# A GNN stack with four layers: other PSUM banks and other places for the last round, and normalisation put first in ScalarE's queue

## Chip, cores and metric

The kernel runs on one core of a Trainium2 chip. The metric is the device time of one execution in microseconds (us), as the median of several runs. Engines are named as in the profile: PE is TensorE, DVE is VectorE, ACT is ScalarE, POOL is GpSimd, SP is SyncE, whose queue issues all DMAs.

## The reference

64 graphs of 128 nodes with 128 features go through four layers, each on the normalised input and with a residual. The helper `_gru_cell` is the usual gated cell with gates r, z and n. The core of it, cut:

```python
def _L0_gnn_ref(x, adj, mask, weight, w_ih, w_hh, b_ih, b_hh):
    A = (adj != 0).astype(x.dtype)
    h = x
    for l in range(weight.shape[0]):                      # 5 steps
        m = jnp.einsum('bnd,de->bne', h, weight[l])
        agg = jnp.einsum('bij,bid->bjd', A, m)
        h = _gru_cell(agg, h, w_ih, w_hh, b_ih, b_hh)
    return h * mask[..., None]
def _L1_gnn_ref(x, adj, theta, W_h, W_t, b_t):
    norm = ((sum(abs(adj), -1) + 1e-06) ** (-0.5))[..., None]
    f_hom = jnp.einsum('bnd,de->bne', x, theta) * norm
    f_hom = jnp.einsum('bnm,bmd->bnd', adj, f_hom) * norm
    f_het = jnp.einsum('bnd,de->bne', x, W_h)
    gate = jax.nn.sigmoid(jnp.einsum('bnd,de->bne', x, W_t) + b_t)
    return jax.nn.elu(gate * f_hom + (1.0 - gate) * f_het)
...   # _L2: two graph convolutions (128 -> 256 -> 128) on 5 groups of the first 25 nodes, summed into them
...   # _L3: relu(A_norm @ (H @ W.T + b) * mask), A_norm = dis * (A + I) * dis
h = jnp.maximum(_layernorm(x, axis=-1), 0.0)
x = x + _L0_gnn_ref(h, adj, nodemask, ...)
h = jnp.maximum(_layernorm(x, axis=-1), 0.0)
x = x + _L1_gnn_ref(h, adj, ...)
h = jnp.maximum(_layernorm(x, axis=-1), 0.0)
x = x + _L2_gnn_ref(h, adj, ...)
h = jnp.maximum(_layernorm(x, axis=-1), 0.0)
x = x + _L3_gnn_ref(h, adj, nodemask, ...)
```

## The kernel before, in words

The 64 graphs are worked in four **rounds** of 16, each round in four **quads** of four graphs; a [128, 512] tile holds a quad. The first layer is a recurrence of five steps on four quads, so 20 **steps** a round and 80 in all (n in the code). Each step issues on PE three state products (L405 to L407 with `h_hi`, `h_lo`), three message products (L405 to L407 with `g_hi`, `g_lo`), a transpose of h (L391) and an aggregation (L400); ACT and DVE compute the gates, in the order ACT L886, L876, L891, L893, L880, L897 and DVE L1337, L1340, L1330, L1326, L1314, L1318.

The later layers of round r run **beside** the steps of round r + 1, and those of the last round after the last step, in what is called the tail here. The order is fixed by a table at the top of the file: each step has two **half steps** (slots), an even one (before the message products on PE, before L891 on ACT) and an odd one (after the step's own work), and each job has a place, such as `TURN1 = 0` or `NORM1 = -2`, counted in half steps from the end of the round's own steps. `due(slot, lead, at)` gives the jobs of a half step; quads follow each other two half steps apart. Every engine runs its own list, in order, and `beside(slot)` on each engine calls the jobs in a fixed sequence. So an instruction that waits holds everything behind it on its engine.

The jobs that matter here, by half step. Second layer of the reference (prefix l1 in the code): `turn_out` L451 turns h back into the bank H_BANK, `residual` L1167 and L1024 add it and take statistics, `mean_variance` L1032, `power` on POOL (L922 to L927) gives scale and shift, `norm_relu` L700 writes `xn` in two halves of two graphs (`NORM1`, `NORM1 + 1`), `turn_and_sum` L463 and L471 (TURN1), ACT reads both into `hT` L738 and `sT` L742, `l1_linear` L485 to L497, ACT reads `gate_th` L749 and `hetS` L751, DVE `diff` L1181, `gated` L1189, `mix` L1192, ACT `neg` L756 and `ex` L760, DVE L1199 and L1201. Third layer (prefix l2): a small DMA brings the first 25 nodes into `xz`, these are normalised and turned (L511), and nine tiles pass through support L524, hidden L535, support2 L547 and conv2 L558; the sum is turned back at L569 and added at L1236. Fourth layer (prefix l3): `NORM3` L700, TURN3 L580 read into `hT` at L818, `l3_linear` L585 and L587 read into `y` at L825, `l3_aggregate` L600, DVE L1247 and L1252, then the store.

There are eight PSUM banks, each [128, 512]. TG, R_BANK, Z_BANK, I_BANK and H_BANK are the recurrence's; the later layers have A_BANK (turned tile, het, support, third linear), B_BANK (sum, hom, hidden, last aggregation) and C_BANK (gate, support2), and borrow H_BANK. `sT`, `gate_th` and `hetS` are one tile each; `hT`, `y`, `mix`, `sup1`, `hid` are double.

In ACT's `beside` the reads of PSUM (`hT`, `sT`, `gate_th`, `hetS`, `y`) stand ahead of `norm_relu`. The first half of `norm_relu` waits for POOL's shift.

## Time and profile before

| | us |
|---|---|
| median of 3 runs | 786.41 |
| lowest, highest | 785.37, 789.0 |
| the profiled execution | 786.07 |
| span of its profile | 784.3 |
| PE busy | 695.3 (89%) |
| DVE busy | 600.0 (77%) |
| ACT busy | 522.0 (67%) |
| POOL busy | 298.9 (38%) |
| mean granted TensorE clock | 0.956 |

The span is the time from the first to the last instruction of the profiled execution; 1.8 us of its own time lie outside it. Busy shares are means over stages with different limits. The last DVE result of the recurrence (the 80th L1318) ends at 690.8 us, so the tail is 93.5 us long, 12% of the span.

### The profile page before, as it was taken

How to read it: one execution, taken by the hardware profiler on the slowest of the kernel's cores; microseconds unless marked ns; L12 is line 12 of the kernel's file. 1: busy time of each engine (PE TensorE's matmuls, PEld its weight loads, DVE VectorE, ACT ScalarE, POOL GpSimd, SP SyncE). 2: the span in 40 equal slices, each digit the busy share in tenths (PEclk: the TensorE clock that was granted, in tenths of full speed). 3: DMA queues.
4: the chain of work that ended last, by engine and by line, in shares of the span. 5: the costliest groups of instructions: out<-in, count | busy, mean ns of one | idle time of the engine just before them, and what ended most of it. 6: DMA issues, size and time to landing. Idle time of an engine off the chain costs nothing.

```text
span 784.3 us, 12362 instructions
## 1 busy us (share of the span) xinstructions
PE 695.3 (89%) x4091; PEld 586.6 (75%) x4091; DVE 600.0 (77%) x1461; ACT 522.0 (67%) x1083; POOL 298.9 (38%) x423
## 2 busy tenths in 40 slices
PE   3899799999999988989999989989999989966865
PEld 3777588788878777878878777878878767765644
DVE  4698997888978966988978966988976967865143
ACT  5566577577778767578768767578776567565433
POOL 4212524553344245363344244373322245342220
PEclk9899999999999999999999999999999999978569
DMA  6610021000000012200000020200000000200001
GB/s 152 163 30 1 2 56 43 14 1 6 5 1 1 27 31 68 81 15 3 10 1 1 7 51 28 61 21 4 9 1 1 1 1 28 67 15 10 2 1 55
DMA packets 47624, 21.08 MB, mean 27 GB/s; under 512 B 9033, under 2 KB 47561, under 8 KB 47561
## 3 DMA queue, kind: packets, MB, share of 16 engines
q1 hardware_dynamic: 47560, 20.29, 9.5%
q8 instruction: 34, 0.56, 0.3%
...
## 4 chain that ended last, share of the span: by engine, by line
PE 42%; DVE 31%; ACT 12%; POOL 9%; issue 5%; DMA 1%; DVEq 0%; SPq 0%; POOLq 0%; ACTq 0%
PE bank L405 6%; PE bank L406 6%; PE bank L407 6%; PE bank L400 5%; DVE zd L1314 4%; DVE hd L1326 4%; DVE h L1318 4%; DVE rh L1337 3%; DVE bank L1340 3%; POOL rstd L925 3%; ACT bank L897 2%; ACT xn L700 2%; PE bank L535 2%; PE bank L600 2%; POOL h_lo L941 2%
## 5 line engine op out<-in xcount | busy, mean ns | idle before, releaser
L941 POOL TENSOR_TENSOR h_lo<-h,h_hi 128x512 fp32r<-128x512 f32 x64 | 81.9, 1280 | 334.0 <-DVE h_hi L1321 334.0
L405 PE MATMUL bank<-h_hi,whh_hi 128*128 128x512 f32 x240 | 107.8, 449 | 13.3 <-DVE rh L1337 12.7
L1337 DVE SCALAR_TENSOR_TENSOR rh<-bank,rh 128x512 f32<-128x512 f32 x80 | 54.9, 687 | 66.8 <-ACT bank L891 66.8
L405 PE MATMUL bank<-g_hi,wc_hi 128*128 128x512 f32 x240 | 103.5, 431 | 0.7 <-DVE h L1318 0.3
L407 PE MATMUL bank<-h_lo,whh_hi 128*128 128x512 f32 x240 | 97.2, 405 | 0.0
L406 PE MATMUL bank<-h_hi,whh_lo 128*128 128x512 f32 x240 | 96.9, 404 | 0.0
L407 PE MATMUL bank<-g_lo,wc_hi 128*128 128x512 f32 x240 | 94.8, 395 | 0.0
L406 PE MATMUL bank<-g_hi,wc_lo 128*128 128x512 f32 x240 | 94.8, 395 | 0.0
L400 PEld LDWEIGHTS bank<-edge,hn 128*128 128x128 f32 x640 | 84.5, 193 | 9.8 <-DVE edge L1040 2.6
L700 ACT ACTIVATE xn<-x_res,shift,rstd 128x128 f32<-128x128 f32 x128 | 55.8, 485 | 49.4 <-POOL shift L927 49.3
L400 PE MATMUL bank<-edge,hn 128*128 128x128 f32 x640 | 85.2, 276 | 2.2 <-DVE edge L1040 2.2
L880 ACT ACTIVATE g_hi<-bank 128x512 fp32r<-128x512 f32 x80 | 47.7, 596 | 50.3 <-PE bank L400 50.2
L897 ACT ACTIVATE bank<-bank,bih 128x512 f32<-128x512 f32 x80 | 52.8, 660 | 30.2 <-DVE bank L1340 29.7
L1330 DVE TENSOR_TENSOR g_lo<-bank,g_hi 128x512 fp32r<-128x512 f32 x80 | 55.0, 688 | 21.7 <-ACT g_hi L880 21.4
L876 ACT ACTIVATE hn<-bank 128x512 f32<-128x512 f32 x80 | 47.7, 596 | 34.8 <-PE bank L391 34.6
L405 PEld LDWEIGHTS bank<-h_hi,whh_hi 128*128 128x128 f32 x240 | 46.4, 193 | 29.5 <-DVE rh L1337 20.9
L925 POOL TENSOR_TENSOR rstd<-var_eps,neg_half 128x4 f32<-128x4 f32 (+1 forms) x64 | 62.6, 979 | 5.0
L1314 DVE SCALAR_TENSOR_TENSOR zd<-gz,hd 128x512 f32<-128x512 f32 x80 | 56.4, 706 | 2.8
L891 ACT ACTIVATE bank<-bank,brz 128x512 f32<-128x512 f32 x80 | 52.2, 653 | 9.5 <-PE bank L407 6.5
L1340 DVE SCALAR_TENSOR_TENSOR bank<-rh,bank 128x512 f32<-128x512 f32 x80 | 55.7, 696 | 2.8
L922 POOL TENSOR_TENSOR var_eps<-mv,eps_ln 128x4 f32<-128x4 f32 (+1 forms) x64 | 22.0, 344 | 92.1 <-DVE mv L1032 75.3
L1318 DVE SCALAR_TENSOR_TENSOR h<-zd,bank 128x512 f32<-128x512 f32 x80 | 55.0, 687 | 2.7
...
## 6 DMA issues: line engine op xcount, KB each, us to landing
...
rows<-in_adj SPq DMA_DIRECT2D x32, 0.6 KB
```

The source lines that it names most:

```text
L400: last = nc.tensor.matmul(TG[:, j * 128:(j + 1) * 128], hn[:, j, :], edge[:, q * QUAD + j, :], start=True, stop=True)
L405: nc.tensor.matmul(dst[:], w_hi, m_hi, start=start, stop=False)
L406: nc.tensor.matmul(dst[:], w_lo, m_hi, start=False, stop=False)
L407: return nc.tensor.matmul(dst[:], w_hi, m_lo, start=False, stop=stop)
L700: last = nc.scalar.activation(dst[:, b, :], src[:, b, :], ACT.Relu, bias=shift[i][:, b:b + 1], scale=rstd[i][:, b:b + 1])
L897: nc.scalar.activation(I_BANK[:], I_BANK[:], ACT.Tanh, bias=bih[:, 2:3]).then_inc(sem["n_ready"], 1)
L925: nc.gpsimd.tensor_tensor(rstd[i][0:p, c], var_eps[i][0:p, c], neg_half[0:p, c], ALU.pow).then_inc(sem[f"ln{L}_pow"], 1)
L941: nc.gpsimd.tensor_tensor(h_lo[q][:], h[q][:], h_hi[q][:].bitcast(f32), ALU.subtract).then_inc(sem["h_lo_new"], 1)
L1314: nc.vector.scalar_tensor_tensor(zd[:], gz[n % 2][:], 1.0, hd[:], ALU.add, ALU.mult).then_inc(sem["zd_ready"], 1)
L1318: nc.vector.scalar_tensor_tensor(h[q][:], zd[:], 0.5, I_BANK[:], ALU.mult, ALU.add).then_inc(sem["h_new"], 1)
L1337: nc.vector.scalar_tensor_tensor(rh[:], R_BANK[:], 1.0, rh[:], ALU.add, ALU.mult).then_inc(sem["rh_ready"], 1)
L1340: nc.vector.scalar_tensor_tensor(I_BANK[:], rh[:], 0.5, I_BANK[:], ALU.mult, ALU.add).then_inc(sem["pre_ready"], 1)
```

## The change

It has three parts.

1. **Banks and buffers.** For the last round only, `spare(r, u, first, second)` gives every other quad or tile a bank of the recurrence: R_BANK beside A_BANK, Z_BANK beside B_BANK, I_BANK beside C_BANK, TG beside H_BANK. The waits before a write then look two units back instead of one (`held`). In the last round the fourth layer's linear goes to C_BANK or I_BANK instead of A_BANK. `sT`, `gate_th` and `hetS` become double tiles, in all rounds.
2. **Places of the last round.** A second table, `LAST`, gives the places of the last round, one quad or one tile a half step instead of every second one, and both halves of a normalisation in the same half step. The tail has 15 steps instead of 19.
3. **Order within a half step, in every round.** In ACT's `beside` the calls of `norm_relu` for NORM1 and NORM3 stand first, ahead of all reads of PSUM. In DVE's `beside` `residual` and `mean_variance` stand ahead of `l1_difference`. In DVE's half steps after the last step `l1_gate` stands ahead of `l1_difference`, and `l3_finish` ahead of `l3_scale`.

The diff, cut to the tables, the rule for places, two of the jobs on PE and the two lists whose order changes; every other job has its bank replaced by `spare(...)` and its place by the last table in the same manner:

```diff
@@ -27,6 +27,13 @@
 CONV2 = [at + 3 + (at + 3) % 2 for at in SUPPORT]
 BACK, AGGR3, NORM3, TURN3, LINEAR3, AGGREGATE3, FINISH3 = 24, 25, 26, 28, 29, 30, 31
 SCALE_LAST = 12
+
+LAST = dict(TURN_OUT=[-4, -2, -1, 0], STATS1=[-4, -2, -1, 0], AGGR1=[-3, -1, 0, 1], NORM1=[-2, 0, 1, 2], TURN1=[0, 1, 2, 3],
+            LINEAR1=[1, 2, 3, 4], GATE1=[2, 3, 4, 5], EXP1=[2, 3, 4, 5], FINISH1=[3, 4, 5, 6], STATS2=[5, 6, 7, 8],
+            NORM2=[6, 7, 8, 9], TURN2=[7, 8, 9, 10], PACK_EARLY=[9], PACK_LATE=[11],
+            SUPPORT=[8, 9, 10, 11, 12, 13, 14, 15, 16], BACK=[20, 21, 22, 23], AGGR3=[21, 22, 23, 24], NORM3=[22, 23, 24, 25],
+            TURN3=[23, 24, 25, 26], LINEAR3=[24, 25, 26, 27], AGGREGATE3=[25, 26, 27, 28], FINISH3=[26, 27, 28, 29],
+            SCALE_LAST=[5, 6, 7, 8], LAST_NORMS=[44])
 
 TURN_ADJ, DEGREES_ABS, DEGREES, GROUP_DEGREES, GROUP_BLOCKS, TURN_BLOCKS = 22, 12, 17, 20, 22, (27, 29)
 DEGREE_NORMS, ADD_IDENTITY, MASK_ROUND, LAST_NORMS, BIAS_ROWS = 26, 31, 34, 38, 24
...
 
-        sT, gate_th, hetS, diff, gated, neg, ex = (sb(n, [128, 512]) for n in
-                                                   ("sT", "gate_th", "hetS", "diff", "gated", "neg", "ex"))
+        diff, gated, neg, ex = (sb(n, [128, 512]) for n in ("diff", "gated", "neg", "ex"))
+        sT, gate_th, hetS = ([sb(f"{n}{i}", [128, 512]) for i in range(2)] for n in ("sT", "gate_th", "hetS"))
         mix = [sb(f"mix{i}", [128, 512]) for i in range(2)]
...
-        def due(slot, lead, at, pace=2, units=QUADS):
+        def due(slot, lead, at, pace=2, units=QUADS, last=None):
 
             found = []
             for r in range(1 if lead < 0 else 0, ROUNDS):
-                u, rest = divmod(slot - SLOTS * (r + lead) - at, pace)
+                here = slot - SLOTS * (r + lead)
+                if last and r == ROUNDS - 1:
+                    found += [(r, u) for u, place in enumerate(LAST[last]) if place == here]
+                    continue
+                u, rest = divmod(here - at, pace)
                 if rest == 0 and 0 <= u < units:
                     found.append((r, u))
             return found
...
 
-        LAST_SLOT = SLOTS * ROUNDS + FINISH3 + 2 * (QUADS - 1)
+        LAST_SLOT = SLOTS * ROUNDS + LAST["FINISH3"][-1]
         TAIL_STEPS = LAST_SLOT // 2 + 1 - ALL
+
+        def spare(r, u, first, second):
+
+            return (first, second)[u % 2] if r == ROUNDS - 1 else first
+
+        def held(r, u):
+
+            return 2 if r == ROUNDS - 1 else 1
 
         def tile_in(k):
...
 
             def turn_out(r, q):
                 pe.wait_ge(sem["h_new"], r * STEPS + STEPS - QUADS + q + 1)
+                dst = TG if r == ROUNDS - 1 and q == 2 else H_BANK
                 if q:
-                    pe.wait_ge(sem["l1_x"], r * QUADS + q)
+                    pe.wait_ge(sem["l1_x"], r * QUADS + (q if dst is H_BANK and q < 3 else 2))
                 elif r:
                     pe.wait_ge(sem["l2_out"], r * QUADS)
-                for j in range(QUAD):
-                    last = nc.tensor.transpose(H_BANK[:, j * 128:(j + 1) * 128], h[q][:, j * 128:(j + 1) * 128], ident[:])
+                if q == 3 and r < ROUNDS - 1:
+                    pe.wait_ge(sem["l1_x"], r * QUADS + 3)
+                if dst is TG:
+                    pe.wait_ge(sem["g_lo_ready"], ALL)
+                for j in range(QUAD):
+                    last = nc.tensor.transpose(dst[:, j * 128:(j + 1) * 128], h[q][:, j * 128:(j + 1) * 128], ident[:])
                 last.then_inc(sem["l1_turned"], 1)
...
             def turn_and_sum(r, q):
 
                 u = r * QUADS + q
+                turned, total = spare(r, q, A_BANK, R_BANK), spare(r, q, B_BANK, Z_BANK)
                 pe.wait_ge(sem["ln1_xn"], u + 1)
-                if q:
-                    pe.wait_ge(sem["l1_het"], u)
+                if q >= held(r, q):
+                    pe.wait_ge(sem["l1_het"], u + 1 - held(r, q))
+                elif q:
+                    pe.wait_ge(sem["rh_ready"], ALL)
+                    pe.wait_ge(sem["z_ready"], ALL)
                 elif r:
                     pe.wait_ge(sem["l3_y"], u)
...
+                src = spare(r, q, C_BANK, I_BANK) if r == ROUNDS - 1 else A_BANK
+                nc.scalar.activation(y[q % 2][:], quad(src[:, :]), ACT.Copy).then_inc(sem["l3_y"], 1)
 
             def beside(slot):
+                for r, q in due(slot, 1, NORM1, last="NORM1"):
+                    norm_relu(1, r, q, x_res, xn, range(2))
+                for r, q in due(slot, 1, NORM1 + 1, last="NORM1"):
+                    norm_relu(1, r, q, x_res, xn, range(2, 4))
+                for r, q in due(slot, 1, NORM3, last="NORM3"):
+                    norm_relu(3, r, q, x_res, xn, range(2))
+                for r, q in due(slot, 1, NORM3 + 1, last="NORM3"):
+                    norm_relu(3, r, q, x_res, xn, range(2, 4))
                 if 1 <= slot < LAYERS:
                     folded_hi(slot)
                 if slot == LAYERS:
                     act.wait_ge(sem["dve_setup"], 1)
                     nc.scalar.activation(fexp[:], fw[:], ACT.Exp, bias=fmax[:]).then_inc(sem["fexp_done"], 1)
-                for r, q in due(slot, 1, TURN1):
+                for r, q in due(slot, 1, TURN1, last="TURN1"):
                     l1_read_turned(r, q)
-                for r, q in due(slot, 1, LINEAR1):
+                for r, q in due(slot, 1, LINEAR1, last="LINEAR1"):
                     l1_read_linear(r, q)
                 for r, k, _ in second_conv(slot)[-1:]:
...
                 for half in range(2):
-                    for r, q in due(slot, 1, NORM1 + half):
-                        norm_relu(1, r, q, x_res, xn, range(2 * half, 2 * half + 2))
-                    for r, q in due(slot, 1, NORM3 + half):
-                        norm_relu(3, r, q, x_res, xn, range(2 * half, 2 * half + 2))
                     for r, q in due(slot, -1, NORM0 + half):
                         norm_relu(0, r, q, x_in, x_in, range(2 * half, 2 * half + 2))
...
-                for r, q in due(slot, 1, LINEAR1):
+                for r, q in due(slot, 1, STATS1, last="STATS1"):
+                    residual(r, q)
+                for r, q in due(slot, 1, AGGR1, last="AGGR1"):
+                    mean_variance(1, r, q)
+                if slot > SLOTS * ROUNDS:
+                    for r, q in due(slot, 1, GATE1, last="GATE1"):
+                        l1_gate(r, q)
+                for r, q in due(slot, 1, LINEAR1, last="LINEAR1"):
                     l1_difference(r, q)
-                for r, q in due(slot, 1, STATS1):
-                    residual(r, q)
-                for r, q in due(slot, 1, AGGR1):
-                    mean_variance(1, r, q)
-                for r, q in due(slot, 1, STATS2):
+                for r, q in due(slot, 1, STATS2, last="STATS2"):
```

ACT, in rounds 2 to 4, at the place where the second layer of the round before begins (half steps 0 and 1, quad 0 read, quad 1 normalised); `bank2 <- bank2,brz` is the gate r of the step (L891), `bank5` the gate n (L897). Before:

```order
L738 ACTIVATE hT0<-bank6 128x512 [waits ln1_turned]
L742 ACTIVATE sT<-bank7 128x512 [waits l1_s]
L700 ACTIVATE xn<-x_res,shift1,rstd1 128x128 [waits ln1_rstd]
L700 ACTIVATE xn<-x_res,shift1,rstd1 128x128
L891 ACTIVATE bank2<-bank2,brz 128x512 [waits gates_r]
L893 ACTIVATE gz0<-bank3,brz 128x512 [waits gates_z]
L880 ACTIVATE g_hi<-bank0 128x512 [waits g_made]
L897 ACTIVATE bank5<-bank5,bih 128x512 [waits pre_ready]
L749 ACTIVATE gate_th<-bank1 128x512 [waits l1_gate_lin]
L751 ACTIVATE hetS<-bank6 128x512 [waits l1_het_lin]
L700 ACTIVATE xn<-x_res,shift1,rstd1 128x128 x2
L886 ACTIVATE rh<-bank4,bhh 128x512 [waits gates_h]
```

In the change:

```order
L754 ACTIVATE xn<-x_res,shift1,rstd1 128x128 [waits ln1_rstd]
L754 ACTIVATE xn<-x_res,shift1,rstd1 128x128
L792 ACTIVATE hT0<-bank6 128x512 [waits ln1_turned]
L796 ACTIVATE sT0<-bank7 128x512 [waits l1_s]
L952 ACTIVATE bank2<-bank2,brz 128x512 [waits gates_r]
L954 ACTIVATE gz0<-bank3,brz 128x512 [waits gates_z]
L941 ACTIVATE g_hi<-bank0 128x512 [waits g_made]
L958 ACTIVATE bank5<-bank5,bih 128x512 [waits pre_ready]
L754 ACTIVATE xn<-x_res,shift1,rstd1 128x128 x2
L803 ACTIVATE gate_th0<-bank1 128x512 [waits l1_gate_lin]
L805 ACTIVATE hetS0<-bank6 128x512 [waits l1_het_lin]
L947 ACTIVATE rh<-bank4,bhh 128x512 [waits gates_h]
```

The two reads `hT0` and `sT` moved behind the `xn` that waits for POOL, and `gate_th` and `hetS` behind the second half of it.

ACT, beside the last steps of the last round, where the fourth layer of round 3 is read (half steps 32 and 33, quad 2 read, quad 3 normalised). Before:

```order
L818 ACTIVATE hT0<-bank6 128x512 [waits ln3_turned]
L700 ACTIVATE xn<-x_res,shift1,rstd1 128x128 [waits ln3_rstd]
L700 ACTIVATE xn<-x_res,shift1,rstd1 128x128
L891 ACTIVATE bank2<-bank2,brz 128x512 [waits gates_r]
L893 ACTIVATE gz0<-bank3,brz 128x512 [waits gates_z]
L880 ACTIVATE g_hi<-bank0 128x512 [waits g_made]
L897 ACTIVATE bank5<-bank5,bih 128x512 [waits pre_ready]
L825 ACTIVATE y0<-bank6 128x512 [waits l3_agg,l3_lin]
L700 ACTIVATE xn<-x_res,shift1,rstd1 128x128 x2
L886 ACTIVATE rh<-bank4,bhh 128x512 [waits gates_h]
```

In the change:

```order
L754 ACTIVATE xn<-x_res,shift1,rstd1 128x128 [waits ln3_rstd]
L754 ACTIVATE xn<-x_res,shift1,rstd1 128x128
L874 ACTIVATE hT0<-bank6 128x512 [waits ln3_turned]
L952 ACTIVATE bank2<-bank2,brz 128x512 [waits gates_r]
L954 ACTIVATE gz0<-bank3,brz 128x512 [waits gates_z]
L941 ACTIVATE g_hi<-bank0 128x512 [waits g_made]
L958 ACTIVATE bank5<-bank5,bih 128x512 [waits pre_ready]
L754 ACTIVATE xn<-x_res,shift1,rstd1 128x128 x2
L882 ACTIVATE y0<-bank6 128x512 [waits l3_agg,l3_lin]
L947 ACTIVATE rh<-bank4,bhh 128x512 [waits gates_h]
```

Here `hT0` moved behind the waiting `xn`, and `y0`, which PE's next aggregation needs, behind the second half of `xn`.

PE, from the last step's end on. Before, the first linear (`bank1<-bias_rows` and after) follows the first quad's turn and sum at once:

```order
L463 MATMUL bank6<-ident,xn 128x128 [waits l3_y,ln1_xn]
L463 MATMUL bank6<-ident,xn 128x128 x3
L471 MATMUL bank7<-adjT,xn 128x128 [waits l3_scaled,adjT_scaled]
L471 MATMUL bank7<-adjT,xn 128x128 x3
L485 MATMUL bank1<-bias_rows,ones_r 128x512 [waits normT_ready,bias_rows_made,late_weights_loaded]
L488 MATMUL bank1<-wl1,hT0 128x128 [waits ln1_h]
L488 MATMUL bank1<-wl1,hT0 128x128 x3
L492 MATMUL bank6<-wl1,hT0 128x128 x4
L497 MATMUL bank7<-wl1,sT 128x128 [waits l1_s_read]
L497 MATMUL bank7<-wl1,sT 128x128 x3
L451 MATMUL bank4<-ident,h3 128x128 [waits l1_x,h_new]
```

In the change:

```order
L481 MATMUL bank4<-ident,h3 128x128 [waits l1_x,h_new]
L481 MATMUL bank4<-ident,h3 128x128 x3
L497 MATMUL bank6<-ident,xn 128x128 [waits l3_y,ln1_xn]
L497 MATMUL bank6<-ident,xn 128x128 x3
L505 MATMUL bank7<-adjT,xn 128x128 [waits l3_scaled,adjT_scaled]
L505 MATMUL bank7<-adjT,xn 128x128 x3
L497 MATMUL bank2<-ident,xn 128x128 [waits z_ready,rh_ready,ln1_xn]
L497 MATMUL bank2<-ident,xn 128x128 x3
L505 MATMUL bank3<-adjT,xn 128x128 [waits adjT_scaled]
L505 MATMUL bank3<-adjT,xn 128x128 x3
L522 MATMUL bank1<-bias_rows,ones_r 128x512 [waits normT_ready,bias_rows_made,late_weights_loaded]
L525 MATMUL bank1<-wl1,hT0 128x128 [waits ln1_h]
```

Turning h of quad 3 (`h3`, which waits for the last step's result) moved ahead of turning quad 0, and turning and summing `xn` of quad 1 (`bank2`, `bank3`) ahead of the first linear.

## Rows read from the trace of the kernel before

**Rows 1.** Busy time by stretch: us, PE PEld DVE ACT POOL busy, PEclk, DMA share, GB/s
```profile
690.00:784.30 94.30, 65.82 (x363) 54.95 (x361) 38.61 (x131) 45.06 (x112) 22.92 (x50) 0.75 0.05 14
500.00:677.00 177.00, 165.54 (x1016) 141.81 (x1015) 144.16 (x331) 121.57 (x251) 70.79 (x89) 0.99 0.05 15
```

**Rows 2.** Timeline, fourth layer of round 2: start us, us, engine, line, op [idle before <-releaser]
```profile
473.80 0.38 PEld L569 LDWEIGHTS bank<-ident,fused 128*25 128x25 f32 x4 [2.15 <-ACT rh L886]
...
484.23 0.60 ACT L818 ACTIVATE hT<-bank 128x512 f32<-128x512 f32 x1 [0.73 <-PE bank L580]
...
486.72 0.88 ACT L700 ACTIVATE xn<-x_res,shift,rstd 128x128 f32<-128x128 f32 x2 [1.89 <-POOL shift L927]
...
487.98 0.65 ACT L891 ACTIVATE bank<-bank,brz 128x512 f32<-128x512 f32 x1
...
489.47 0.19 PEld L405 LDWEIGHTS bank<-h_hi,whh_hi 128*128 128x128 f32 x1 [0.46 <-DVE rh L1337]
...
490.77 0.59 ACT L825 ACTIVATE y<-bank 128x512 f32<-128x512 f32 x1
...
491.50 1.13 PE L600 MATMUL bank<-y,adjTI 128*128 128x128 f32 x8
```

**Rows 3.** Timeline, second layer of round 1, its first two quads
```profile
341.30 0.88 ACT L700 ACTIVATE xn<-x_res,shift,rstd 128x128 f32<-128x128 f32 x2 [1.13 <-POOL shift L927]
...
342.09 0.64 ACT L891 ACTIVATE bank<-bank,brz 128x512 f32<-128x512 f32 x1
...
345.35 0.60 ACT L751 ACTIVATE hetS<-bank 128x512 f32<-128x512 f32 x1
...
347.50 1.12 DVE L1181 SCALAR_TENSOR_TENSOR diff<-bank,norm,hetS 128x128 f32<-128x128 f32 x4
...
348.76 1.13 PE L471 MATMUL bank<-adjT,xn 128*128 128x128 f32 x8
```

**Rows 4.** Timeline, the last step and the first linear of the tail
```profile
684.95 0.88 ACT L700 ACTIVATE xn<-x_res,shift,rstd 128x128 f32<-128x128 f32 x2 [4.10 <-POOL shift L927]
...
685.73 0.64 ACT L891 ACTIVATE bank<-bank,brz 128x512 f32<-128x512 f32 x1
...
690.07 0.69 DVE L1318 SCALAR_TENSOR_TENSOR h<-zd,bank 128x512 f32<-128x512 f32 x1
...
691.91 0.77 PE L485 MATMUL bank<-bias_rows,ones_r 128*128 128x512 f32 x1
...
695.23 1.06 PE L497 MATMUL bank<-wl,sT 128*128 128x128 f32 x8
```

**Rows 5.** Timeline, the tail's second layer and the start of the third
```profile
712.18 0.55 POOL L922 TENSOR_TENSOR var_eps<-mv,eps_ln 100x1 f32<-100x1 f32 x1 [5.78 <-DVE mv L1210]
...
718.61 0.68 PE L524 MATMUL bank<-w_sb,zone 128*100 128x256 f32 x2 [0.34 <-ACT zone L770]
...
723.20 0.70 DVE L1201 SCALAR_TENSOR_TENSOR x_res<-mix,x_res 128x512 f32<-128x512 f32 x1
```

**Rows 6.** Busy time in two stretches of the third layer, columns as in rows 1
```profile
730.00:732.00 2.00, 2.00 (x10) 1.88 (x10) 0.29 (x1) 0.45 (x2) 2.00 (x3) 0.50 0.00 0
...
746.00:748.00 2.00, 1.74 (x13) 1.32 (x13) 0.37 (x2) 0.86 (x3) 0.00 (x0) 1.00 0.00 0
```

**Rows 7.** Timeline, the turn back and the fourth layer in the tail
```profile
753.27 0.59 PEld L569 LDWEIGHTS bank<-ident,fused 128*25 128x25 f32 x4 [1.48 <-DVE fused L1228]
...
758.32 1.65 ACT L700 ACTIVATE xn<-x_res,shift,rstd 128x128 f32<-128x128 f32 x4 [5.57 <-POOL shift L927]
...
774.46 1.13 PE L600 MATMUL bank<-y,adjTI 128*128 128x128 f32 x8 [0.78 <-ACT y L825]
...
776.71 0.19 PEld L585 LDWEIGHTS bank<-bias_rows,ones_r 128*128 128x128 f32 x1 [0.92 <-ACT hT L818]
...
778.88 1.13 PE L600 MATMUL bank<-y,adjTI 128*128 128x128 f32 x8 [0.78 <-ACT y L825]
...
780.78 0.69 DVE L1252 SCALAR_TENSOR_TENSOR x_res<-scaled,x_res 128x512 f32<-128x512 f32 x1
```

203 lines of the change are left out of this document (115 added, 88 removed).

## Prediction, before the run

> **What bounds the kernel now.** I read the table of stretches first. In the rounds PE works 165.5 of 177.0 us; in the tail it works 65.8 of 94.3 us at a mean granted clock of 0.75 [rows 1]. So the two have different laws. In the rounds PE is close to full, and a delay on another engine costs time as soon as PE has to stop for it. In the tail no engine is full: DVE has 38.6 us, ACT 45.1 us, and the time is made by the chains from engine to engine and by PE's clock. The change touches both: its banks and places concern the tail alone, its third part (the order in ACT's and DVE's lists) every round. I then read the timeline around each moved instruction.
>
> **Part 1, the order in every round.** The first half of `norm_relu` waits for POOL's shift. Before, ACT did its reads of PSUM while that shift was being made: `hT` at 484.23, then 1.89 us idle, `xn` at 486.72, a read, and gate r at 487.98 [rows 2]. In the change `hT` stands behind `xn`. From the starts of `xn`, the next read and gate r, a half `norm_relu` holds ACT 0.78 us and a read 0.48 us [rows 2]; I use 0.8 and 0.5.
>
> Fourth layer, beside steps, once a round:
> - Half steps 28 and 29. `hT` after `xn` makes gate r, and with it the whole step's chain up to L886, 0.5 us later. PE waits for L886 there (L569, idle 2.15 us before it) [rows 2]. Cost 0.5 us.
> - Half steps 30 and 31. The same 0.5 us; PE has slack there, so nothing at once, but DVE and POOL make the shift of quad 3 some 0.4 us later.
> - Half steps 32 and 33. Gate r comes 0.5 + 0.4 = 0.9 us later. PE's R product waited for DVE's `rh` already, starting at 489.47 [rows 2], so PE stops 0.9 us more. Then `y` stands behind the second half of `xn`: it ended at 491.36, and PE's aggregation began at 491.50 [rows 2]. 0.8 us later less 0.14 us of slack is 0.7 us.
> - Sum 2.1 us a round.
>
> Second layer, once a round:
> - Half steps 0 to 2. ACT waits 1.13 us before `xn` at 341.30, with both reads done by then; gate r at 342.09 [rows 3]. Now both reads come after: gate r 1.0 us later, and so DVE's h and h_hi, behind which `diff` stands. `hetS` is later by 1.0 + 0.8 us, but ended 1.55 us before `diff`, so it adds little; `mean_variance` (0.37 us) now stands ahead of `diff`. `diff` ran from 347.50 to 348.62, and PE's sum L471, which waits for it, began at 348.76 [rows 3]. I take 1.4 us.
> - Half steps 3 and 4. The same chain, already late by that, adds nothing; the second half of `xn` comes earlier, for which PE waited about 0.3 us there, but PE waits for `diff` right behind.
> - Half steps 5 and 6. Again two reads behind `xn`, then `hetS` behind its second half: 0.7 us more at `diff`.
> - Sum 2.1 us a round.
>
> These stretches are beside three rounds of steps (later layers of rounds 1, 2, 3), so 3 × (2.1 + 2.1) = **12.6 us**. Where PE isn't full afterwards a part could be made good, and contention could change the terms: bounds 4 us (only the two places where PE has no slack at all, 0.7 and 0.7, each three times) and 16 us. That the double tiles free anything in the rounds I cost at nothing, since PE is in order and had read the single ones long before.
>
> **Part 2, the tail.** I follow the first chain by its parts, all times on the clock of the trace before.
> - The last step. ACT does four `xn` instead of two ahead of its gate r [rows 4]; four take 1.65 us, two 0.88 us [rows 7, 4]. h ends 0.8 us later, at 691.5 instead of 690.76 [rows 4].
> - The first linear. DVE then does the residual and the statistics of quad 2 before `mean_variance` of quad 1, POOL makes the shift, together an estimated 4.4 us, and ACT four `xn`, 1.65 us [rows 7]: `xn` of quad 1 is whole at 697.6. PE turns and sums quad 1 (12 matmul rows at the low clock, some 2.5 us) and only then begins the first linear: at 700.1 instead of 691.9 [rows 4]. 8 us are lost here.
> - The other quads. Quad 0's linear took 4.4 us before (691.91 to 696.29, most of it at the low clock) [rows 4]; it now ends at 704.2. Then `diff` 1.12 and the sum, some 1.0 [rows 3], and the linear, three groups of that size and a bias row, 3.0 us: quad 1 at 709.3, quad 2 at 714.4; quad 3, whose sum went in ahead, at 717.4. DVE's elementwise work of the last quads follows: x_res whole at 726.2, before at 723.9 [rows 5]. The pace is better than before, but doesn't win the 8 us back.
> - Third layer. The statistics of the first quad's zone stand behind `mix` of quad 3 on DVE: POOL starts at 722.9, not 712.18 [rows 5]. PE turns the zones of quads 0 and 1 before the first support, 728.4 instead of 718.61 [rows 5]; with all four zones turned PE can run without a stop from 734.
> - From there the two banks help. Before, the nine tiles took from 718.6 to the turn back at 753.27 [rows 5, 7], and for most of it PE ran at the low clock, 1.2 GHz: even where it was busy 2.00 of 2.00 us it had 0.50 [rows 6], because stops of about 1 us lay between. At 746 it had 1.00 [rows 6]. A tile has 12 matmuls; at ten in 2.00 us [rows 6] the nine tiles are 21.6 us, and the wider supports make it 25 us. I take 4 us of it at the low clock, the rest at 1.7 us a tile (13 matmuls in 1.74 us busy at the high one [rows 6]), with a last stretch in which the tiles drain: L569 at 752.4, before 753.27 [rows 7]. If the clock stayed low, 759.
> - Fourth layer. Before, a quad took 4.42 us (774.46 to 778.88) with PE waiting 0.78 us for `y` and 0.69 us for `hT` [rows 7]. In PE's new list the turn of a later quad lies under the wait for `hT`, but the linear and the aggregation still follow each other with `y` between, so the pace is 3.6 us. The first `xn` comes 1.5 us later (DVE does two residuals before the first `mean_variance`), and the first aggregation 2.4 us. 3 × 0.8 = 2.4 us back: from L569 to the end 30.4 us, before 31.0 us. The last L1252 ended at 781.47 [rows 7].
> - Sum of the tail: 0.9 + 0.6 = **1.5 us less**, between 9 less and 6 more.
>
> The Trainium skill, page Perfetto Trace Analysis, section Optimizing Tensor Performance, says that independent matmul groups should rotate through PSUM banks, so that ACT's and DVE's reads of one lie under the next group's matmuls. That speaks for this change; the rival "banks pay" below is what it would give here, while my sum has the reads hidden only where PE's list has other work between.
>
> The sum: 786.07 (the profiled execution) + 12.6 - 1.5 = 797.2; the median of the three runs is 0.3 us above that execution, so 797.5 us.
>
> **Rivals.**
> 1. *Banks pay, order free.* The tail's waits on reads go: four on `hT` of 0.69 and three on `y` of 0.78 (one and two of them in [rows 7]), and six tiles of the third layer run at the high clock, 1.7 instead of 2.6 us: 2.8 + 2.3 + 5.4 = 10.5 us, and in the rounds PE makes good what it stops. 776 us. For it: 94 us of tail with PE at 70%. Against: the first linear behind quad 1, and `y` with 0.14 us of slack.
> 2. *They cancel.* A tail won by some 6 us and half of the rounds' cost: 786.4 + 6 - 6 = 786 us. It decides if DVE's and POOL's work is faster or better overlapped than I follow.
> 3. *The cold tail* (slower, like the forecast). The third layer stays at 1.2 GHz, as it did at 730 [rows 6], 6 us more: 804 us.
> 4. *The places don't bite.* Every wait in the rounds is hidden and the tail is my sum: 785 us. Against it stand the rows with PE waiting for L886, `rh` and `diff`.
>
> **Chances.** Forecast (sum between 791 and 801) 0.52, rival 3 0.13, rival 2 0.13, rival 4 0.10, rival 1 0.12. 0.5% (3.9 us) is about what a measurement of this kernel can tell from no change. Faster by over that, below 782.5: rival 1 and a little of 4, 0.15. Within, up to 790.3: rivals 2 and 4, 0.22. Slower: 0.63. The range 784 to 804 leaves out rival 1 and the worst of rival 3.
>
> **What would show it.** Right: PE idle before the fourth layer's aggregation, ended by `y`, once a round; PE idle before the sum of quad 1, ended by `diff`, over 1 us, once a round; a round about 4 us longer; the first linear of the tail near 8 us after the last h; the span from the last h to the end near 92 us. Wrong: round times unchanged (then part 1 falls), or a tail under 86 us (then part 2). The clock's row in the tail's third layer tells rival 3 from the forecast.

## The result: 1% slower, and where the time went

| | before | after |
|---|---|---|
| median, us | 786.41 | 795.4 |
| lowest, highest | 785.37, 789.0 | 793.36, 795.8 |
| profiled execution; its span | 786.07; 784.3 | 795.4; 792.8 |
| start of the first h to the end of the last h | 657.6 | 670.9 |
| last h to the end (tail) | 93.5 | 88.4 |

The ratio of the times is 1.0105, with a 95% interval of 1.0081 to 1.0128: slower. It is worked out from all runs of both kernels, and is not the quotient of the two medians (1.0114). The forecast was 797.5 us, 784 to 804.

The stretches after, columns as in [rows 1]: the tail, and 177 us of the rounds that end as far ahead of the last h as there.

```profile
704.40:792.80 88.40, 57.84 (x364) 49.31 (x364) 38.16 (x129) 43.70 (x112) 23.59 (x50) 0.81 0.05 15
513.70:690.70 177.00, 161.73 (x987) 138.01 (x987) 138.72 (x319) 118.10 (x247) 66.69 (x86) 0.99 0.04 13
```

In the rounds PE works 161.7 us of 177, before 165.5 [rows 1]: the work is the same, spread over more time. In the tail PE's clock is 0.81 instead of 0.75, and the same matmuls take 57.8 us instead of 65.8. The page names the new wait of the rounds. It is row L754 of its groups, with busy us, mean ns, and the idle time before it:

```profile
L754 ACT ACTIVATE xn<-x_res,shift,rstd 128x128 f32<-128x128 f32 x128 | 55.1, 485 | 91.5 <-POOL shift L988 91.4
```

On the page of before the same `norm_relu` had 49.3 us of it. Idle time costs nothing by itself; what it costs shows in the steps. A step's length here is the distance between the starts of two h (L1318 before, L1384 after). Steps 40 to 59 stand for the three rounds (the corresponding ones of 20 to 39 and 60 to 79 grew too), and 79 is the last step. In us:

```text
step n         40    41    42    54    55    56    57    79
before       8.83 10.38 10.34  9.81  9.81 10.26  6.46  8.30
after        9.53 10.49 11.31 10.30 10.29 10.76  7.20  9.07
```

All others from 40 to 59 are the same within 0.03 us. Steps 40 to 42 lie beside the second layer, 54 to 57 beside the fourth: 1.8 and 2.2 us a round.

The fourth layer after, for [rows 2] (timeline: start us, us, engine, line, [idle before <-releaser]):

```profile
493.71 0.88 ACT L754 ACTIVATE xn<-x_res,shift,rstd 128x128 f32<-128x128 f32 x2 [3.71 <-POOL shift L988]
494.50 0.57 ACT L874 ACTIVATE hT<-bank 128x512 f32<-128x512 f32 x1
...
495.45 0.65 ACT L952 ACTIVATE bank<-bank,brz 128x512 f32<-128x512 f32 x1
...
498.25 0.87 ACT L754 ACTIVATE xn<-x_res,shift,rstd 128x128 f32<-128x128 f32 x2
499.02 0.58 ACT L882 ACTIVATE y<-bank 128x512 f32<-128x512 f32 x1
...
499.75 1.13 PE L654 MATMUL bank<-y,adjTI 128*128 128x128 f32 x8 [0.69 <-ACT y L882]
```

ACT waits 3.71 us where it waited 1.89, with `hT` ready to be read. `xn` to gate r is 1.74 us, before 1.26. And `y` stands behind the second half of `xn`, so that PE stops for it; in [rows 2] PE did not.

The second layer after, for [rows 3]:

```profile
345.28 0.88 ACT L754 ACTIVATE xn<-x_res,shift,rstd 128x128 f32<-128x128 f32 x2 [3.05 <-POOL shift L988]
346.07 0.57 ACT L792 ACTIVATE hT<-bank 128x512 f32<-128x512 f32 x1
346.54 0.58 ACT L796 ACTIVATE sT<-bank 128x512 f32<-128x512 f32 x1
347.02 0.66 ACT L952 ACTIVATE bank<-bank,brz 128x512 f32<-128x512 f32 x1
...
353.98 1.13 PE L505 MATMUL bank<-adjT,xn 128*128 128x128 f32 x8 [0.59 <-DVE diff L1243]
```

The tail after, for [rows 4], [rows 5] and [rows 7]; the last h ended at 704.36:

```profile
708.42 1.65 ACT L754 ACTIVATE xn<-x_res,shift,rstd 128x128 f32<-128x128 f32 x4 [6.23 <-POOL shift L988]
709.97 0.57 ACT L792 ACTIVATE hT<-bank 128x512 f32<-128x512 f32 x1
710.12 0.66 PE L497 MATMUL bank<-ident,xn 128*128 128x128 f32 x4 [2.03 <-ACT xn L754]
...
711.43 0.48 PE L522 MATMUL bank<-bias_rows,ones_r 128*128 128x512 f32 x1
...
716.00 1.13 PE L505 MATMUL bank<-adjT,xn 128*128 128x128 f32 x8 [0.73 <-DVE diff L1243]
...
736.72 0.40 PE L551 MATMUL bank<-ident,xz 100*128 100x100 f32 x1 [8.34 <-ACT xz L820]
...
780.84 1.13 PE L654 MATMUL bank<-y,adjTI 128*128 128x128 f32 x8 [0.78 <-ACT y L882]
...
784.31 1.13 PE L654 MATMUL bank<-y,adjTI 128*128 128x128 f32 x8 [0.78 <-ACT y L882]
```

The first linear is 7.1 us behind the last h, before 1.15. Then PE stops for 8.34 us until the first zone (1.45 before), and the third layer starts late: its first support is 35.2 us behind the last h, before 27.9. What it wins back comes after that. The clock (the number before the DMA share, with columns as in [rows 1]) reaches the high level at 750, in the middle of the nine tiles, and a quad of the fourth layer takes 3.47 us, before 4.42:

```profile
748.00:750.00 2.00, 2.00 (x11) 1.91 (x10) 0.29 (x1) 0.82 (x4) 0.00 (x0) 0.55 0.00 0
750.00:752.00 2.00, 1.82 (x14) 1.35 (x12) 0.29 (x1) 1.94 (x11) 0.00 (x0) 1.00 0.00 0
```

### The profile page after: what moved, and what is told of

Same layout as the page of the kernel before. It is cut to its first block, busy times and chain, and to the rows that moved or that the text cites. A ratio compares the mean times of both kernels' runs of the same rounds, so it can differ in the third digit from the quotient of the medians.

```text
span 792.8 us, 12383 instructions
## 1 busy us (share of the span) xinstructions
PE 686.8 (87%) x4091; PEld 580.7 (73%) x4091; DVE 598.5 (75%) x1461; ACT 517.2 (65%) x1083; POOL 295.7 (37%) x423
## 4 chain that ended last, share of the span: by engine, by line
PE 35%; DVE 33%; ACT 13%; POOL 11%; issue 5%; DMA 1%; DVEq 0%; SPq 0%; POOLq 0%; ACTq 0%
PE bank L430 6%; PE bank L432 5%; PE bank L431 5%; DVE zd L1380 5%; PE bank L425 5%; DVE hd L1392 5%; DVE h L1384 4%; POOL rstd L986 4%; DVE bank L1406 3%; DVE rh L1403 3%; ACT bank L958 3%; POOL h_lo L1002 2%; ACT xn L754 2%; DVE h_hi L1387 2%; PE bank L575 2%
## 5 line engine op out<-in xcount | busy, mean ns | idle before, releaser
L430 PE MATMUL bank<-h_hi,whh_hi 128*128 128x512 f32 x240 | 106.8, 445 | 13.3 <-DVE rh L1403 12.8
L754 ACT ACTIVATE xn<-x_res,shift,rstd 128x128 f32<-128x128 f32 x128 | 55.1, 485 | 91.5 <-POOL shift L988 91.4
L958 ACT ACTIVATE bank<-bank,bih 128x512 f32<-128x512 f32 x80 | 52.9, 661 | 29.1 <-DVE bank L1406 28.9
L937 ACT ACTIVATE hn<-bank 128x512 f32<-128x512 f32 x80 | 47.7, 596 | 31.6 <-PE bank L416 31.3
L1384 DVE SCALAR_TENSOR_TENSOR h<-zd,bank 128x512 f32<-128x512 f32 x80 | 55.0, 687 | 2.7
L954 ACT ACTIVATE gz<-bank,brz 128x512 f32<-128x512 f32 x80 | 55.0, 687 | 1.6
```

The source lines that it names most:

```text
L430: nc.tensor.matmul(dst[:], w_hi, m_hi, start=start, stop=False)
L754: last = nc.scalar.activation(dst[:, b, :], src[:, b, :], ACT.Relu, bias=shift[i][:, b:b + 1], scale=rstd[i][:, b:b + 1])
L958: nc.scalar.activation(I_BANK[:], I_BANK[:], ACT.Tanh, bias=bih[:, 2:3]).then_inc(sem["n_ready"], 1)
L1384: nc.vector.scalar_tensor_tensor(h[q][:], zd[:], 0.5, I_BANK[:], ALU.mult, ALU.add).then_inc(sem["h_new"], 1)
```

## The experiments

Two theories were tested. Of the rounds: the order of ACT's and DVE's lists costs some 4.2 us a round; the rival is that the double tiles and their waits cost it. Of the tail: PE's list (turn and sum of quad 1 ahead of the first linear) makes it late, and the places, not the banks, give the pace. All ratios are to the kernel before, with 95% intervals. The last step's length is in us; all other marks are read from the profiled executions, in us behind the end of the last h (first linear: its bias row, in e8 its first product with data; x_res q0: start of quad 0's last DVE operation of the second layer; back: the first turn back, L569 before).

```text
              last  first  x_res  first   back   end    ratio
              step  linear q0     support
before        8.30   1.15  13.54  27.85  62.51  93.51
after         9.07   7.07  22.99  35.18  59.28  88.40   1.0105
e1            9.08   7.65  24.60  36.81  61.08  90.19   0.9984
e2            8.31   1.15  14.03  28.33  59.95  91.02   1.0130
e3            9.07   7.07  23.00  35.20  59.19  88.33   1.0097
e4            9.07   7.07  23.00  35.21  59.13  88.26   1.0061
e5            9.07   7.48  28.14  40.33  64.67  95.40   1.0060
e6            9.06   3.38  18.24  30.43  54.71  83.84   0.9886
e7            8.30   7.07  24.61  36.80  61.20  91.96   0.9953
e8            9.07   4.30  18.20  30.01  64.26  96.09   1.0041
e9            9.06   3.38  15.06  29.87  53.10  81.82   0.9889
e10           8.30   1.15  12.97  27.28  58.23  89.61   0.9935
e11           9.07   3.38  19.49  31.69  54.96  85.95   0.9902
e12           8.30   3.38  15.16  27.89  54.34  85.38   0.9895
```

### e1: the order of before in the rounds

On ACT, with the same for NORM3, and on DVE `l1_difference` ahead of `residual` up to the last step:

```diff
-                for r, q in due(slot, 1, NORM1, last="NORM1"):
-                    norm_relu(1, r, q, x_res, xn, range(2))
+                if slot >= SLOTS * ROUNDS - 4:
+                    for r, q in due(slot, 1, NORM1, last="NORM1"):
+                        norm_relu(1, r, q, x_res, xn, range(2))
...
+                if slot < SLOTS * ROUNDS - 4:
+                    for r, q in due(slot, 1, NORM1, last="NORM1"):
+                        norm_relu(1, r, q, x_res, xn, range(2))
```

> The changed kernel with its places, banks and double tiles, but in the rounds the order of before: norm_relu at the end of ACT's beside, l1_difference ahead of residual and mean_variance in DVE's. Theory (the order in the rounds costs 4.2 us a round, the tail is a gain of its own): the last h about 12.5 us earlier than in the changed kernel, span from last h to end 88.4 us as there, so 795.4 - 12.5 = 783 us, some 3.5 us under the kernel before. Rival A (the double tiles and their waits cost in the rounds, the order is hidden): the last h stays within 3 us of the changed kernel's, 793 to 796 us. Rival B (the tail is faster only since POOL's and ACT's backlog was left behind in the rounds): last h early, but a tail of 93 us, 787 us.

784.84 us, 0.9984 (0.9966 to 1.0003). From the start of the first h to the start of the last it needs 657.65 us, 0.79 more than before (656.86), and 0.77 of that is the last step. So banks, double tiles and waits cost the rounds nothing; the whole 12.5 us in the trace is the order. Rival A falls. The tail is 90.2 us: rival B (93 us) falls as it was put. But it is 1.8 us longer than the changed kernel's 88.4, and these come with the clock: there PE ran at the high level from 709 on (sT and the first linear, 1.00), and here, 7.5 to 9.5 us behind the last h, at 0.50:

```profile
699.00:701.00 2.00, 2.00 (x10) 1.90 (x9) 0.00 (x0) 1.68 (x4) 1.92 (x3) 0.50 0.00 0
```

Part of rival B may stand in this. The tails of e3 and e4, which keep half of the changed order in the rounds, are as short as the changed kernel's (88.3) and have no low stretch there either; e5 and e7, with the order of before, have it. With one trace of each it stays open whether the order in the rounds brings it about.

### e2: only the changed order in the rounds

The kernel before with the same two moves, up to half step 155; banks, tiles and tail of before.

> The kernel before with the changed order in the rounds alone (norm_relu first in ACT's beside, l1_difference behind mean_variance in DVE's, both up to the last round's first place); its tail is untouched. Theory: 3 x 4.2 = 12.6 us later at the last h, tail 93.5 us as before: 786.4 + 12.6 = 799 us. Rival A (double tiles and waits cost, not the order): 786 to 788 us.

797.27 us, 1.0130 (1.0107 to 1.0153), which is 10.2 us more, 8.4 to 12.0. From the first h to the last it needs 12.8 us more than before, the changed kernel without its last step 12.5. Rival A falls again. By the medians the order alone is slower than the whole change (795.4 us), but the two intervals overlap.

One part of the expectation failed: the tail, whose lists are those of before, is 91.0 us and not 93.5. So the span grew by 10.4 us, about what the medians say. The difference lies in the third layer, with one set of banks in both kernels: from the first support to the turn back 31.6 us instead of 34.7. The same 8 us of it, some 47 to 55 us behind the last h, before and then e2:

```profile
738.00:746.00 8.00, 7.99 (x34) 6.75 (x33) 1.03 (x4) 4.16 (x17) 0.00 (x0) 0.52 0.00 0
```

```profile
751.00:759.00 8.00, 7.32 (x47) 6.12 (x45) 1.11 (x4) 5.31 (x23) 0.00 (x0) 0.89 0.01 2
```

Equal lists, and a clock of 0.52 in one trace and 0.89 in the other. Why is open; it matters for e10 below.

### e3 and e4: one layer at a time

e3 puts back the fourth layer's `norm_relu`, e4 the second layer's with DVE's order.

> The changed kernel with norm_relu of the fourth layer alone at its old place in the rounds. Theory (2.1 us a round are the fourth layer's; the steps of the two traces give 2.2): 795.4 - 6.5 = 789 us, and no idle time of PE ended by y there in the rounds. Rival (a delay in one layer uses up slack that the other then lacks, so either alone gives back little): over 792 us.

> The changed kernel with the second layer's norm_relu on ACT and l1_difference on DVE at their old places in the rounds, the fourth layer's norm_relu first. Theory (2.1 us a round by my sum, 1.8 to 2.2 by the steps of the two traces): 795.4 - 6 = 789.5 us. Rival as for the fourth layer: over 792 us. The gains of the two alone should add up to that of both, 12.5 us.

e3 793.57 us, 1.0097 (1.0069 to 1.0125); e4 791.31 us, 1.0061 (1.0041 to 1.0081). Together they give back 0.5%, both at once 1.2%. The theory's sum misses that, and for e3 the time is the one that the rival named (over 792 us). The steps, of one trace each, in us:

```text
step n         40    41    42    54    55    56    57    79
e1           8.82 10.38 10.36  9.83  9.81 10.28  6.45  9.08
e3           9.53 10.49 11.32  9.81 11.30 10.26  6.45  9.07
e4           8.54 10.38 10.33 10.30 10.30 10.76  7.21  9.07
```

e4 is additive in the trace: steps 41 and 42 are those of before and step 40 is 0.3 us shorter still, 6.2 us in all up to the last h. In e3 steps 54, 56 and 57 are those of before, but step 55 takes 11.30 us instead of 9.81, and so does step 35. Both kernels have the same lists there. Busy time and clock in step 35, e1 first (PE's busy time is the first number behind 2.00):

```profile
294.00:296.00 2.00, 0.25 (x2) 0.26 (x3) 1.57 (x7) 2.00 (x7) 0.57 (x1) 1.00 0.00 0
296.00:298.00 2.00, 2.00 (x21) 2.00 (x20) 1.54 (x6) 0.42 (x2) 1.92 (x4) 1.00 0.00 0
```

and e3:

```profile
296.00:298.00 2.00, 0.39 (x4) 0.39 (x5) 1.43 (x7) 2.00 (x7) 0.71 (x1) 1.00 0.00 0
298.00:300.00 2.00, 2.00 (x13) 2.00 (x11) 1.65 (x6) 0.04 (x1) 1.87 (x4) 0.56 0.00 0
300.00:302.00 2.00, 2.00 (x11) 1.92 (x10) 0.59 (x1) 1.25 (x3) 0.20 (x1) 0.59 0.00 0
```

PE stops in both for the same 2.15 us (for ACT's `rh`). In e3 the granted clock then falls to the low level for some 3.5 us and the step loses 1.5 us; in e1 it stays high. It isn't e3's order that does it: e10 (below), whose lists in the rounds are those of before, has the same loss in step 35 (11.28 us), behind the same stop of 2.15 us:

```profile
296.00:298.00 2.00, 2.00 (x14) 2.00 (x13) 1.75 (x6) 0.00 (x0) 1.84 (x5) 0.61 0.00 0
```

The two turns make 3 us of e3's profile; without them the gains of the two traces add up to 12.8 us, against 12.5. But the medians don't follow from it: e3's profiled execution, with that loss, took 790.3 us, and e4's 786.5 us (its fastest), 3.3 and 4.8 us under their medians. What the slower executions lose is open: only the profiled ones have a trace.

### e5 and e6: what holds the first linear

In e5 ACT's second-layer `norm_relu` stands behind the reads in the tail too. e6 adds, on PE and in ACT's reads:

```diff
+                if slot > SLOTS * ROUNDS:
+                    for r, q in due(slot, 1, LINEAR1, last="LINEAR1"):
+                        l1_linear(r, q)
                 for r, q in due(slot, 1, TURN1, last="TURN1"):
                     turn_and_sum(r, q)
...
+                if slot > SLOTS * ROUNDS:
+                    for r, q in due(slot, 1, LINEAR1, last="LINEAR1"):
+                        l1_read_linear(r, q)
                 for r, q in due(slot, 1, TURN1, last="TURN1"):
                     l1_read_turned(r, q)
```

> The changed kernel with the order of before in ACT's and DVE's lists in the rounds (784.8 us as measured), and now in the tail too ACT's second-layer norm_relu behind its reads of PSUM; PE's list is untouched. Theory (the first linear is late since PE turns and sums quad 1 ahead of it): first linear still about 7 us after the last h, 784 to 786 us. Rival (it is late since hT of quad 0 stands behind xn of quad 1 on ACT): first linear some 3 to 4 us earlier, 781 us.

> As the kernel with the reads first, and in the tail the linear of a quad stands ahead of turn and sum of the next quad, on PE and in ACT's reads. Theory: first linear 2.6 to 3 us after the last h instead of 7.0, and since the third layer waits for the zones that hang on it, the tail is 3 to 4.4 us shorter: 781 us. Rival A (ACT needs 5.3 us a quad for xn, four reads and two exponential passes, or DVE's list, so the lead is given back by quad 3): x_res of quad 3 at 33 us after the last h as now, 784 to 785 us. Rival B (sums wait for later reads): slower, 787 us.

e5 789.40 us, 1.0060 (1.0033 to 1.0086): the first linear did stay at 7.5, but the kernel lost 4.6 us against e1 by the medians (6.0 by the ratios), which neither theory expected. With PE's list as it was, `xn` of quad 3 now stands behind four reads and two exponential passes, and PE waits for it:

```profile
710.03 1.63 ACT L754 ACTIVATE xn<-x_res,shift,rstd 128x128 f32<-128x128 f32 x4
...
711.72 0.99 PE L497 MATMUL bank<-ident,xn 128*128 128x128 f32 x4 [2.51 <-ACT xn L754]
712.50 1.92 PE L505 MATMUL bank<-adjT,xn 128*128 128x128 f32 x8
```

The sum takes 1.92 us there, in the changed kernel the sums of quads 2 and 3 take 1.13 (quad 2's at 716.00 above): after the stop the clock was at the low level again.

e6 776.18 us, 0.9886 (0.9855 to 0.9917): the first linear at 3.4 instead of 7.7, `x_res` of quad 0 at 18.2 instead of 24.6, the tail 83.8 us instead of 90.2, which is more than the 3 to 4.4 us of the theory. So two lists held the first linear: PE's, and ACT's, where `hT` of quad 0 stood behind `xn` of quad 1 (708.42 and 709.97 above). ACT's alone did not free it (e5). PE's alone was not run; in e8 below, where no turn and sum of quad 1 stands ahead of it in PE's list, its first product with data waited for that `hT`. Rival A, that ACT or DVE gives the lead back, falls: `x_res` of quad 3 came at 26.9, in e1 at 33.3.

### e7: xn in two halves

The second half of quad 0 goes back to half step 159.

> The changed kernel with the order of before in the rounds, and xn of quad 0 in the last step in two halves, one a half step, as before. Theory: the last step takes 8.30 us instead of 9.07, the tail stays, so 784.8 - 0.8 = 784.0 us. Rival (quad 0's turn waits for the second half): the last step is as short, but the tail 0.8 us longer, 784.8 us.

782.38 us, 0.9953 (0.9936 to 0.9970), by the ratios 2.4 us under e1 where the theory had 0.8, with intervals that overlap a little. The last step is 8.30 again, the first linear 7.07; the 0.8 us is not moved elsewhere in the second layer. The tail's 92.0 us are lost later, in a fourth layer at the low clock, where e1's was high for the same matmuls:

```profile
764.00:766.00 2.00, 2.00 (x11) 2.00 (x11) 0.29 (x1) 1.01 (x3) 0.00 (x0) 0.50 0.00 0
```

### e8 and e10: banks without the places

e8 is e1 with the last table filled with the old places (two half steps a quad). e10 is more strict: all orders of before too, so that banks and double tiles differ from the kernel before, and the places of three second convolutions of the last round (15, 19 and 21 instead of 16, 20 and 22).

> The changed kernel with the order of before in the rounds, its double banks in the tail, but the places of before there (two half steps a quad). Theory (the places make the first linear late, the banks make the fourth layer's pace): first linear 1.5 us after the last h, fourth layer 1 to 3 us shorter than 31.0, tail 89 to 91 us, 782 to 785 us. Rival (the banks give nothing where each read still stands next to the product that it waits for in PE's list): the last h to the end 93 us, 786 to 787 us.

> The kernel before, with the second set of banks in the last round and the double tiles, and nothing else: every list has the order of before but for two second convolutions. Theory (PE's, ACT's and DVE's lists keep a read next to the product that it waits for, so the banks free nothing by themselves; the fourth layer's pace stays 4.42 us a quad): 93 to 94 us from the last h to the end, 785 to 787 us, no change. Rival (the banks are what makes the tail shorter, the places only follow): pace under 4 us and the nine tiles faster, 780 to 782 us.

e8 789.01 us, 1.0041 (1.0012 to 1.0069), outside both expectations: it tested another thing than meant. `norm_relu` still stood first on ACT, and at the old places `hT` of quad 0 waits for quad 1's `xn`:

```profile
693.34 1.65 ACT L754 ACTIVATE xn<-x_res,shift,rstd 128x128 f32<-128x128 f32 x4 [4.29 <-POOL shift L1000]
...
694.89 0.57 ACT L792 ACTIVATE hT<-bank 128x512 f32<-128x512 f32 x1
...
695.52 2.08 PE L525 MATMUL bank<-wl,hT 128*128 128x128 f32 x8 [7.39 <-ACT hT L792]
```

e10 781.57 us, 0.9935 (0.9911 to 0.9959). My theory expected no change and was wrong: some 5 us are gained (3.2 to 7.0). Where, its one trace doesn't settle. In it the tail is 4.0 us shorter than before, most of it in the third layer: the first support to the turn back takes 31.0 us instead of 34.7, and the clock is high for tiles that ran low before. But e2 has 31.6 us there with one set of banks, and e8, with two sets, 34.3 us. The 8 us of above, e10 and then e8:

```profile
739.00:747.00 8.00, 7.90 (x51) 6.46 (x51) 1.51 (x7) 5.36 (x21) 0.00 (x0) 0.93 0.01 2
```

```profile
738.00:746.00 8.00, 7.62 (x30) 6.12 (x30) 0.99 (x4) 3.75 (x17) 0.00 (x0) 0.50 0.00 0
```

So the third layer's length goes with the clock, and that the second set of banks brings the high clock is not shown; against e2's tail e10's is 1.4 us shorter. The three second convolutions, which lie in this layer too, were not tried apart. The theory was right for the fourth layer: 31.4 us after the turn back (before 31.0), and PE waits for each read as in [rows 7]:

```profile
771.51 1.13 PE L654 MATMUL bank<-y,adjTI 128*128 128x128 f32 x8 [0.78 <-ACT y L882]
...
773.77 0.50 PE L638 MATMUL bank<-bias_rows,ones_r 128*128 128x512 f32 x1 [0.69 <-ACT hT L874]
...
775.93 1.13 PE L654 MATMUL bank<-y,adjTI 128*128 128x128 f32 x8 [0.78 <-ACT y L882]
```

4.42 us a quad, with two sets of banks. The Trainium skill (page Perfetto Trace Analysis, section Optimizing Tensor Performance) has independent groups rotate through banks so that reads hide. In the fourth layer, whose list has no other work between a product and its read, this case shows no gain from banks alone. For the nine tiles no run here tells them from the clock.

### e9: DVE's finish first

```diff
+                if SLOTS * ROUNDS < slot < SLOTS * ROUNDS + 5:
+                    for r, q in due(slot, 1, FINISH1, last="FINISH1"):
+                        l1_finish(r, q)
                 if slot >= SLOTS * ROUNDS:
                     for r, q in due(slot, 1, LINEAR1, last="LINEAR1"):
                         l1_difference(r, q)
```

> The kernel with the linear first (776.2 us as measured), and on DVE in the tail the finish of quads 0 and 1 (the two operations that make x_res) ahead of the difference of quads 2 and 3. In five tails so far the end came 65.5 us after x_res of quad 0, whatever lay ahead of it. Theory A (that x_res, through the transfer of its zone, sets the third layer's start): x_res of quad 0 about 3.5 us earlier, and the end too, 773 us. Theory B (DVE's list sets it: the zone's statistics stand behind mix of quad 3, and DVE works without a stop from the difference of quad 2 on): x_res of quad 0 3.5 us earlier, but the statistics only by 1 us, 775 us. Rival (the finish delays the differences for which PE waits): 777 to 778 us.

777.35 us, 0.9889 (0.9860 to 0.9919), no gain over e6, which is the rival's time. (The expectation says that five tails ended 65.5 us after `x_res` of quad 0; it was 65.4 to 65.6 in after, e1 and e6, and 67.2 and 67.3 in e5 and e7.) `x_res` of quad 0 came 3.2 us earlier, the first support only 0.6. Of the two mechanisms the rows bear out theory B: the zone's statistics stand in DVE's list behind `mix` of quad 3, which sets them, not the transfer:

```profile
706.53 0.69 DVE L1277 SCALAR_TENSOR_TENSOR x_res<-mix,x_res 128x512 f32<-128x512 f32 x1
...
714.16 0.69 DVE L1268 SCALAR_TENSOR_TENSOR mix<-gated,hetS 128x512 f32<-128x512 f32 x1
714.77 0.29 DVE L1283 BATCH_NORM_STATS2 stats<-xz 100x6 f32<-100x128 f32 x1
```

### e11: the fourth layer at its old places

e6 with BACK to FINISH3 two half steps a quad, banks kept.

> The kernel with the linear first, but in the last round the fourth layer at its old pace of two half steps a quad, with its two sets of banks. Theory (the places, not the banks, give the 3.46 us a quad): pace 4.4 us again, 776.2 + 3 x 0.9 = 779 us. Rival (the banks give it): pace 3.5 us, 776 us.

779.16 us, 0.9902 (0.9874 to 0.9931). The four aggregations again come 4.7, 4.4 and 4.4 us apart (e6: 3.5, 3.5 and 3.0), and the turn back to the end takes 31.0 us instead of 29.1:

```profile
763.44 1.13 PE L654 MATMUL bank<-y,adjTI 128*128 128x128 f32 x8 [0.78 <-ACT y L886]
...
767.88 1.13 PE L654 MATMUL bank<-y,adjTI 128*128 128x128 f32 x8 [0.78 <-ACT y L886]
```

The places give the pace. In the medians the 1.8 us don't stand clear: the intervals of e6 and e11 overlap.

### e12: all together

> What the runs so far speak for, together: the order of before in the rounds, the linear first in the tail, xn of quad 0 in two halves, DVE's finish of quads 0 and 1 first; and two more steps in the third layer: POOL's four adjTI scalings (1.04 us each) behind the zones' powers instead of between them, and the first support one half step earlier, between the turns of zones 0 and 1. Theory: 0.8 us from the last step, 0.6 us from DVE's list, 1 to 3 us since zone 3 and the first tile come earlier: 772 to 775 us. Rival (the third layer's length is made by PE's clock, which rises at the same time after the stop, whatever comes first): 775 to 776 us.

777.83 us, 0.9895 (0.9877 to 0.9912): no better than e6, and over both expectations. The first support came 2.5 us earlier than in e6, but zones 2 and 3 are turned at 33.1 and 37.0 (e9: 31.9 and 35.0), since ACT's reads of the first tile now stand ahead of their normalisation, and the clock rises later. The same stretch of the third layer (731 to 733), e12 first, then e9:

```profile
731.00:733.00 2.00, 2.00 (x12) 1.99 (x11) 0.29 (x1) 0.81 (x2) 0.00 (x0) 0.58 0.00 0
```

```profile
731.00:733.00 2.00, 1.84 (x13) 1.31 (x12) 0.29 (x1) 2.00 (x13) 0.00 (x0) 1.00 0.00 0
```

The first support is followed by 26.4 us up to the turn back, in e6 by 24.3, and the fourth layer ran mostly at the low clock (31.0 us, in e6 29.1). That is the rival's mechanism: an earlier first tile is lost if the clock does not follow. e6, e9, e11 and e12 are all faster than both kernels; among them the intervals decide nothing.

## Why the prediction was right, point by point

- **Fourth layer beside steps, 2.1 us a round.** Measured 2.2 (steps 54 to 57: 0.49, 0.48, 0.50, 0.74). The stop for `y` is as predicted: 0.7, and PE's wait is 0.69. The division was off: half steps 30 and 31, costed at nothing, took 0.48, and gate r's 0.9 in half steps 32 and 33 was 0.50. The 0.4 us that I added for quad 3's shift did not come on top.
- **Second layer, 2.1 us a round.** Measured 1.8: 0.70, 0.11 and 0.97 where I had 1.4, 0 and 0.7. PE's stop for `diff` is 0.59 us, and not over 1 us as I named for a sign. ACT's two reads cost where they delay gate r; `hetS` and `mean_variance` behind them added little.
- **3 × 4.2 = 12.6 us.** 12.5 in the traces of after and e1. By the ratios it is 9.5 us (after against e1, 1.0105 - 0.9984) and 10.2 (e2). The traces show where the rest went: with the changed order in the rounds the tail was shorter, by 1.8 us (after against e1) and 2.5 us (e2 against before), both times with another clock. The sum took the rounds and the tail as independent; whether the order causes the shorter tail, or chance does twice, is open. That banks and double tiles are free in the rounds was right: 0.02 us in e1, apart from the last step.
- **The last step, 0.8 us.** 9.07 - 8.30 = 0.77; e7 takes it back.
- **The first linear, 8.6 us behind the last h (700.1 - 691.5).** It is 7.1, which is 5.9 more than before. The failed terms: `xn` of quad 1 was whole 5.7 us after the last h (I had 6.1), and turn and sum, costed at the low clock with 2.5 us, took 1.3 at the high one. The cause named, PE's list, is half of it; e5, e6 and e8 show that ACT's list holds it as well. (A slip in the working: quad 0's linear, 700.1 + 4.4, ends at 704.5 and not 704.2.)
- **Third layer.** First support at 35.2 behind the last h, predicted 36.9; from there to the turn back 24.1 us, predicted 24.0. The number came out, but the mechanism, that from there the two banks help, is not confirmed. Of the 10.6 us won, 7.8 lie between the first and the fifth support (19.5 us before, 11.7 after): the zones of the four quads are turned within 8 us, before within 16. With the banks alone it is 16 us still (e8, e10), so that part is the places'. The last tiles come 1.8 us apart at the high clock, with two sets of banks (after, e10) and with one (e2), and 2.5 to 2.9 at the low one, again with one (before) and two (e8). The closer places were never run without the banks. My reason for its start (statistics behind `mix` of quad 3) is confirmed by e9.
- **Fourth layer, 30.4 us.** 29.1. The pace was 3.46, 3.47 and 3.04 us, predicted 3.6, and the first aggregation came 1.9 us later than before, predicted 2.4.
- **The tail.** 93.5 to 88.4 in the two traces, 5.1 us, where I had 2.3. Of the 2.8 us between, some 1.7 are clock (e1, with the same lists from half step 156 on, needs 90.2, and its first support is at 36.8, as predicted) and 1.3 the fourth layer's pace.
- **The rivals.** Rival 4 (rounds hidden) falls by e1 and e2. Rival 1 (banks pay, order free) falls as a whole by the order's cost, but the banks do pay something: 0.65% by e10 (0.4 to 0.9), though not in the waits on reads of the fourth layer that it named, which are all still there. Rival 2 (they cancel) falls too: the tail won 5.1 us, near its 6, but the rounds cost 12.5 and not half of that. Rival 3 (cold third layer) did not come.

Of the change, in traces: the order in the rounds costs 12.5 us. The banks alone give 4.0 us against the trace of before (93.5 to 89.6) and 1.4 against e2's tail, which has the same lists. The places give the fourth layer's pace (1.8 us, e11), and lose the start of the second layer (some 6 us in `x_res` of quad 0, e6 against e1), because the lists were packed without moving the linear ahead. The third layer's shorter way (34.7 to 24.1 us) comes with places and banks together.
